# TensorE's register loads of the expert numbers in a routed feed-forward block: one load for eight blocks of rows

**Profiler page.** How to read it: one execution, slowest core, us unless ns; L and a number is a source line. 1 busy time by engine, 2 the same in 40 slices (tenths; PEclk the granted TensorE clock), 3 DMA queues, 4 the chain that set the end, 5 groups by cost and what they waited for, 6 DMA issues and landing times.

```text
span 774.9 us, 19494 instructions
## 1 busy us (share of the span) xinstructions
PE 699.7 (90%) x3422; PEld 520.7 (67%) x3423; DVE 415.1 (54%) x1471; ACT 380.9 (49%) x1179; POOL 415.5 (54%) x437
## 2 busy tenths in 40 slices
PE   2989999999999996899999999999998999898947
PEld 2666766666666654576678878888766666676736
DVE  3257685868586897445433223323455555555525
ACT  2354444343534542245566666666555555555520
POOL 1000757475757575746677776565545454555530
PEclk9999999999999998799999999999999999999989
DMA  5598223232323235746576876565777887777627
GB/s 165 174 361 274 106 90 121 82 121 86 118 85 122 89 121 189 257 129 207 181 257 223 270 235 197 166 182 171 236 240 251 267 270 244 218 249 242 189 107 287
DMA packets 85195, 146.78 MB, mean 189 GB/s; under 512 B 13827, under 2 KB 67485, under 8 KB 84896
## 3 DMA queue, kind: packets, MB, share of 16 engines
q1 hardware_dynamic: 60576, 87.02, 36.0%
q0 software_dynamic: 19968, 55.09, 19.3%
q10 hardware_dynamic: 4608, 4.20, 1.6%
HBM read 81.85 MB, written 68.59 MB: 194 GB/s over the span
## 4 chain that ended last, share of the span: by engine, by line
PE 45%; DVE 20%; DMA 12%; issue 8%; ACT 3%; DVEq 3%; SPq 1%; ACTq 0%; POOL 0%; POOLq 0%
PE bank L841 15%; DMA ga_all<-y_dram 10%; PE bank L874 9%; PE bank L680 4%; PE bank L830 4%; PE bank L647 3%; PE bank L853 2%; PE bank L885 2%; PE bank L804 2%; DVE h2T L1444 2%; DVE dn_s L1347 2%; ACT dn_s L900 1%; DVE dn_s L1350 1%; DMA y_dram<-h,place 1%; DVE th L1221 1%
## 5 line engine op out<-in xcount | busy, mean ns | idle before, releaser
L584 POOL DMA_INDIRECT y_dram<-h,place x224 | 222.6, 994 | 166.5 <-ACT h L1045 60.7
L555 POOL DMA_INDIRECT sorted_dram<-rows,pos x192 | 189.5, 987 | 166.0 <-issue 129.3
L841 PE MATMUL bank<-gu_s,V 128*128 x896 | 231.8, 381 | 6.1 <-ACT V L1025 6.1
L841 PEld LDWEIGHTS bank<-gu_s,V 128*128 128x128 f32 x896 | 152.8, 190 | 20.5 <-issue 8.9
L874 PE MATMUL bank<-dn_s,h2T 128*128 x448 | 141.5, 398 | 0.1
L1045 ACT COPY h<-bank 128x256 f32<-128x256 f32 x224 | 83.7, 374 | 69.0 <-PE bank L874 68.4
L1031 ACT ACTIVATE h2T<-bank 128x128 f32<-128x128 f32 x224 | 62.2, 278 | 69.1 <-PE bank L841 67.8
L1025 ACT COPY V<-bank 128x256 f32<-128x256 f32 x224 | 84.9, 379 | 16.3 <-PE bank L841 10.4
L874 PEld LDWEIGHTS bank<-dn_s,h2T 128*128 128x128 f32 x448 | 67.5, 190 | 24.0 <-issue 5.9
L853 PE MATMUL bank<-ident,h2T 128*128 128x128 f32 x224 | 63.5, 283 | 18.7 <-DVE h2T L1444 18.0
L1037 ACT COPY h2T<-bank 128x128 f32<-128x128 f32 x224 | 58.7, 262 | 19.5 <-PE bank L853 19.2
(11 more groups left out here) (183 smaller groups left out, 982.4 us busy)
## 6 DMA issues: line engine op xcount, KB each, us to landing
hT<-sorted_dram SPq DMA_DIRECT2D x84, 152.0 KB
KT<-sorted_dram SPq DMA_DIRECT2D x84, 152.0 KB
shared<-y_dram SPq DMA_DIRECT2D x12, 768.0 KB
ga_all<-y_dram SPq DMA_DIRECT2D x12, 768.0 KB
gu_s<-guT SPq DMA_DIRECT2D x2, 4096.0 KB, 28.3
gu_s<-y_dram SPq DMA_DIRECT2D x8, 768.0 KB, 9.2
sorted_dram<-pad SPq DMA_DIRECT2D x33, 152.0 KB
V<-sorted_dram SPq DMA_DIRECT2D x28, 152.0 KB
```

Of the source, the lines that this page charges most:

```text
L555: g.indirect_dma_start(out=sorted_dram[:, :], out_offset=bass.IndirectOffsetOnAxis(ap=pos[p][:, t, j:j + 1].bitcast(U32), axis=0), in_=row ...
L584: g.indirect_dma_start(out=y_dram[:, :], out_offset=bass.IndirectOffsetOnAxis(ap=dest[n][:, 0:1].bitcast(U32), axis=0), in_=yb[n], in_offs ...
L841: last = mm(bank[2 + n % 2][:, 0:2 * I], xgT[n % 2][:, P * k:P * (k + 1)], gu_s[:, k, bass.ds(e, 1), :].rearrange("p a n -> p (a n)"), sta ...
```

**Starting point.**

- time, median of 3 runs: 778.59 us (776.38 to 785.39)
- profiled execution, its own time: 776.7 us
- profiled execution, its span: 774.9 us
- TensorE matmuls, busy in the span: 699.7 us (90%)
- TensorE weight loads: 520.7 us (67%)
- VectorE: 415.1 us (54%)
- ScalarE: 380.9 us (49%)
- GpSimd: 415.5 us (54%)
- mean granted TensorE clock: 0.982

**Reference program.**

```python
x = L0_attn_x                                     # 8 sequences x 512 tokens x 256, float32
h = _layernorm(x) * (1 + ca) + sa
x = x + ga * attention(h, W)                      # causal, one head; K and V from W
h = _layernorm(x) * (1 + cb) + sb
# feed-forward over T = 4096 tokens
scores = sigmoid(h @ gate_weight.T)               # 32 experts, in 8 groups
topk_idx = top 6 experts of each token, out of its best 4 groups
tw = 2.5 * scores[topk_idx] / sum(scores[topk_idx])
routed = sum over experts e: combine[:, e] * ((silu(h @ gu_e[:128].T) * (h @ gu_e[128:].T)) @ dn_e.T)
shared = (silu(h @ shared_gate.T) * (h @ shared_up.T)) @ shared_down.T
x = x + gb * (routed + shared)
```

**Change tried.** TensorE's eight registers are loaded at the head of a turn by one load of eight words, in place of one load of one word in each block. The stages that reach back into the turn before (the up product of its last block, the down products of its last three) take their experts from three more registers, to which the last three numbers are moved before the load. VectorE's own loads, one word for each block, stay.

```diff
+            DEEP = 3
             expert_reg = [pe.alloc_register(f"expert{n}") for n in range(XG)]
-
-            def load_expert(i, q, n, at):
-                pe.reg_load(expert_reg[n], expert_row[0:1, bass.ds(i, 1)])
+            turn_ago = [pe.alloc_register(f"expert_ago{n}") for n in range(DEEP)]
+
+
+            def experts_of_turn(q):
+                if not (isinstance(q, int) and q == 0):
+                    for j in range(DEEP):
+                        pe.reg_mov(turn_ago[j], expert_reg[XG - DEEP + j])
+                if not (isinstance(q, int) and q == BLOCKS // XG):
+                    pe.reg_load(expert_reg, expert_row[0:1, bass.ds(q * XG, XG)])
+
+            def expert_of(at):
+                reg = expert_reg[at] if at >= 0 else turn_ago[DEEP + at]
+                return pe.snap(reg, min_val=0, max_val=E - 1)
...
             def up(i, q, n, at):
 
-                e = pe.snap(expert_reg[n], min_val=0, max_val=E - 1)
+                e = expert_of(at)
...
             def down(i, q, n, at):
-                e = pe.snap(expert_reg[n], min_val=0, max_val=E - 1)
+                e = expert_of(at)
...
-            run_blocks(pe, [turn_rows, up, load_expert, turn_hidden, down], [0, 1, 0, 2, 3], HEAD,
+            run_blocks(pe, [turn_rows, up, turn_hidden, down], [0, 1, 2, 3], HEAD, experts_of_turn,
                        later=lambda: pe.wait_ge(table_loaded, 2))
```

**Predicted.** The expert stage was taken as bound by TensorE until about 540 us, later by waits for VectorE and ScalarE. About 0 us saturated, at most 1 or 2 us late, some tenths added by moves: 777.5 us, no change, range 768 to 789.

**After the run.** Slower: a run takes 0.81% more time than it did.

| | before | after |
|---|---|---|
| time, median of 20 runs each | 779.33 us (776.38 to 785.39) | 785.91 us (782.05 to 790.93) |
| ratio after / before | | 1.0081, 95% interval 1.0065 to 1.0097 |
| profiled execution, its own time | 776.7 us | 788.25 us |
| profiled execution, its span | 774.9 us | 786.5 us |
| TensorE matmuls, busy | 699.7 us | 702.5 us |

The change makes the kernel 0.8% slower, some 6.6 us. The profiled execution after is one of the longer ones, so that the two spans differ by more (11.6 us) than the medians (6.6 us). In the kernel after, L841, L852, L864 and L885 are what L830, L841, L853 and L874 were.

What follows compares the result with a forecast made beforehand.

Steps and rivals of the forecast that it cites:

- What bounds the stage: Expert stage until about 540 us: TensorE itself is the limit, busy 59.99 of 60 us, one block per 1.63 us.
- Neither leaves a mark in that pace: Inside TensorE's 1.63 us block, the old one-word register load and the loop's branch cause no gap between instructions.
- What is removed is hidden: Some 196 of 224 TensorE loads removed, all hidden behind queued matmuls: about 0 us gained in the saturated part.
- The way to slower that it named: Eight-word load at turn's head, only 0.44 us queued ahead; 0.48 us exposed in 28 turns: 13 us, 792 us.
- The late part: After 540 us TensorE waits for VectorE's hidden rows and ScalarE's copies; fewer loads gain at most 1 or 2 us.
- The moves: 84 register moves added on TensorE, costing some tenths of a us.

**Why the prediction was wrong.**

It forecast 777.5 us, no change, in a range of 768 to 789. The time, 785.91 us, lies in the range, but it moved, and to the slower side. The main cause: the eight-word load at the head of a turn (eight blocks) stands in TensorE's sequencer right behind the loop's branch, with too little work queued ahead, and the next block starts later. Where TensorE is the limit, in turns 10 to 15, the step at the edge, from the start of a turn's last matmul to that of the next turn's first, takes about 0.95 us in place of 0.22, so that 0.73 us are lost a turn. With the same load and the same moves put behind the up product in mid-turn the kernel took 0.9985 (0.9960 to 1.0010) of the time before, against 1.0081 (1.0065 to 1.0097) at the head.

- **What bounds the stage: right.** TensorE is full from 480 to 540 us, 1.63 us a block. That is why a pause of the sequencer passes into the time at once.
- **"Neither leaves a mark in that pace": the step that failed.** It took the loop's branch and the old loads as hidden, and put the added load at nothing: its sum holds some tenths for the moves, and no term for the load. The block it read the pace from, 501.86 to 503.49 us, lies inside a turn. At a turn's edge the trace of before has a mark, 0.12 us lost one step behind the branch. The sequencer there spends 0.22 us on the branch and 0.06 on register operations, and the rows' turn, which it must queue next, is needed 0.43 us after the down product began. Nothing of the next block is queued until the load is through: at every edge of turns 10 to 15 the rows' turn starts 0.16 us behind the end of the load. This holds for the changed kernel, for the kernel before with only the first block's one-word load moved to the head, and for the changed kernel without its moves. A load that costs nothing in mid-turn, where rows' turn and up product are already queued, therefore shows at the head.
- **What is removed is hidden: right for most of the loads, not for those right behind the branch.** In turns 10 to 15 the mark of 0.12 us a turn went away when no load stood there: with the eight-word load in mid-turn the turns took 13.02 us in place of 13.14, the full pace. In the earlier loop, turns 4 to 9, the trace of before shows more: in turn 9 the first two blocks took 2.14 and 2.04 us in place of 1.63, with one-word loads of 0.54 and 0.48 us in them. In the whole time this does not show: with the load in mid-turn the ratio is 0.9985, and in that kernel's profiled execution two of the turns 4 to 9 waited 1.4 us for VectorE's hidden rows instead.
- **The way to slower that it named: the right mechanism, with its terms mis-sized.** It took 0.48 us for an exposed load, from VectorE's issue times, in all 28 turns: 13 us, 792 us. (VectorE's own one-word loads took 0.31 us by the median in the kernel before, so those issue times hold more than the load.) The pause is larger, 0.73 us, since the load takes 0.68 us and stands behind the branch. But only 12 turns pay, the turns 4 to 15. Their twelve steps at the edge grew by 8.7 us together, while the turns lost 6.4 us. The difference, 2.3 us, is what went away elsewhere in these turns, most of it the marks of the old loads behind the branch; that part is read from one profiled execution of each kernel. In the first four turns, which are unrolled and have no branch, the step at the edge grew only from 0.22 to 0.50 us. In the last twelve, where output tiles are loaded and summed, the pause is there (0.2 to 0.8 us of issue in nine of them), at the heads behind a branch above all: the step is 0.99 to 1.15 us at these six and 0.40 to 0.80 at the other six. But the turns are paced by other waits: turns 16 to 26 took 178.1 us with the load at the head and 178.5 with it in mid-turn, where the edge has no pause. So the 3 us by which they differ from the profile before (175.2) aren't the pause.
- **The late part: no gain is shown.** It allowed 1 or 2 us at most for the turns that also sum output tiles. By the times just given, single executions differ by 3 us there, so that a gain that small could not be told.
- **The moves: right that they are small.** Without them the ratio is 1.0082 (1.0050 to 1.0113).

The Trainium skill, "Advanced Engine Details and Errata", section Sequencer Loop, says that control instructions run in the sequencer's own code, and that engine instructions can still be read and queued meanwhile. If a register load is taken as such a control instruction, the trace disagrees, and the measurement decides: TensorE stood idle for 0.58 us with a load of 0.71 us ahead, and the rows' turn behind it started only 0.16 us after the load's end.

The Trainium skill, on the same page ("Advanced Engine Details and Errata"), section Control Flow Timing, gives about 108 ns for a compare-and-branch. In the loops of the expert stage the branch that goes back to the loop's head took 207 to 237 ns in TensorE's sequencer, and 76 to 83 ns where a loop ends; the measurement decides.

**What to carry to other kernels.**

In this kernel a load of 0.69 us in TensorE's sequencer cost nothing where the up product was queued ahead of it, and one of 0.68 us cost 0.73 us a turn behind the loop's branch, where TensorE was the limit. So count register work by place and not by number: put a long load right behind the instruction group that queues most, and keep the place behind a loop's branch clear. Fewer and longer loads can be slower than many short ones, as 28 loads in place of 224 were here. When a steady pace is read from a trace, read it across a loop's edge as well as inside it, and look up the sequencer's own rows by source line, since busy times leave them out.

**What was unexpected of the hardware.**

An eight-word load of registers from SBUF took 0.59 us at the least and one of one word 0.30, so that seven more words add 0.29 us, 42 ns each. Single loads took longer, up to 1.11 us for one word and 1.07 for eight; no run tells what makes them so. In the kernel without moves the load at the edge took a median of 0.79 us at the heads of turns 10 to 15, where it took 0.70 with them, and so ate up the 0.1 us that the moves gave free; no run tells why.
